# A transformer layer on eight cores: TensorE turns five chunks, and the borders of stages are passed engine by engine

## The diff under test

In the first stage TensorE turns the tiles of chunks 0, 1, 3, 5 and 7 by products with the identity into its banks, from which VectorE copies them; transposing transfers remain for chunks 2, 4 and 6. Five x tiles are loaded at the start instead of two. The key/value weights come in four pieces of whole stretches of a row, and the query weights are asked for at once instead of after a number of normalised tiles. In the second stage each engine passes the border by waits on what it needs, in head 0 or 1, not by the shared counter at its start; the rotation tables and the x chunks for the third stage are asked for in parts. The first head's operands and two pairs of gate and up tiles come in whole transfers. At the border to the fourth stage and inside it the hidden tiles come in whole transfers, and the output weights are asked for later in each block.

```diff
+            xb = [b_[:] for b_ in xb] + [qx.bitcast(F32)[:, i * D:(i + 1) * D] for i in range(3)]
+            TURNED = (0, 1, 3, 5, 7)
...
+                def foreign(n, m, own):
+                    return weave(kv(n), {0: [T(m, 0), B(m, 2)], 1: [T(m, 1), B(m, 3), ("qc", n - 1)], 2: [T(m, 2)],
+                                         3: [T(m, 3)], 4: [("xs", m)] if own else []})
...
-                ev = [(k, 0, t) for t in range(4) for k in ("L1", "L2")]
-                ev += weave(kv(0), {0: L(1, 0), 2: L(1, 1)})
-                ev += weave(q(0, 0, 1, 2), {0: L(1, 2) + [("xs", 0)]})
-                ev += [("L1", 1, 3), ("L2", 1, 3)]
+                ev = [A(0, 0), B(0, 0), A(0, 1), T(0, 0), B(0, 1), A(0, 2), T(0, 1), B(0, 2), A(0, 3), T(0, 2), B(0, 3),
+                      T(0, 3), A(1, 0), B(1, 0), A(1, 1), B(1, 1)]
+                ev += weave(kv(0), {0: [T(1, 0), A(1, 2), B(1, 2)], 1: [T(1, 1), A(1, 3), B(1, 3)], 2: [T(1, 2)],
+                                    3: [T(1, 3)]})
+                ev += weave(q(0, 0, 1, 2), {0: [("xs", 0)]})
                 ev += kv(1)
...
@@ a_sync, the transposing transfers
                 for _, n, t in kinds("L2"):
+                    if n in TURNED:
+                        continue
                     g.wait_ge(xn_done, XN[n, t])
...
@@ a_gp, the weights
-                for r in range(NRKV):
-                    cols = slice(r * 128, (r + 1) * 128)
-                    e.dma_start(out=r3(wkvd[:], NDC)[:, :, cols], in_=r3(wkvd_d, NDC)[:, :, cols]).then_inc(kvw_in, 16)
+                H = NDC * KVR // 4
+                for z in range(4):
+                    e.dma_start(out=wkvd[:, z * H:(z + 1) * H], in_=wkvd_d[:, z * H:(z + 1) * H]).then_inc(kvw_in, 16)
                 e.dma_start(out=wkr[:], in_=wkr_d).then_inc(kvw_in, 16)
-                def load_wq(z, tiles):
+                for z in range(4):
                     cols = slice(z * 384, (z + 1) * 384)
-                    g.wait_ge(xn_done, tiles)
                     e.dma_start(out=r3(wqd[:], NDC)[:, :, cols], in_=r3(wqd_d, NDC)[:, :, cols]).then_inc(qw_in[z], 16)
...
@@ a_tensor
+                    if ev_[0] == "T":
+                        _, n, t = ev_
+                        g.wait_ge(xn_done, XN[n, t])
+                        for j in range(4):
+                            k = SLOT[n, "t", 4 * t + j]
+                            g.wait_ge(freed, k - 2)
+                            for i in range(4):
+                                dc = 4 * j + i
+                                mm = e.matmul(ps_mm[k % 3][:, i * 128:(i + 1) * 128],
+                                              xn[(n * 4 + t) % 2][:, dc * 128:(dc + 1) * 128], i16[:],
+                                              start=True, stop=True)
+                            mm.then_inc(t_mm, 1)
...
@@ a_vec
+                    elif ev_[0] == "T":
+                        _, n, t = ev_
+                        place_free(g, n)
+                        for j in range(4):
+                            k = SLOT[n, "t", 4 * t + j]
+                            g.wait_ge(t_mm, TMM[n, "t", 4 * t + j])
+                            e.tensor_copy(r3(xt[n % 2][:], NDC)[:, 4 * j:4 * j + 4, t * 128:(t + 1) * 128],
+                                          r3(ps_mm[k % 3][:], 4)).then_inc(freed, 1)
...
@@ r_sync, second stage
-                e.wait_ge(stage_done, ENGINES)
-                for c in range(8):
-                    e.dma_start(out=r3(kvcn[:], NRKV)[:, :, c * 512:(c + 1) * 512],
-                                in_=r3(kvscr[c * 128:(c + 1) * 128, :], NRKV)).then_inc(kv_in, 16)
-                for h, k in HALVES:
+                for idx, (h, k) in enumerate(HALVES):
+                    if (h, k) == (2, 0):
+                        g.wait_ge(stage_done, ENGINES)
+                        g.wait_ge(kv_out, 16 * 8)
+                        for c in range(8):
+                            e.dma_start(out=r3(kvcn[:], NRKV)[:, :, c * 512:(c + 1) * 512],
+                                        in_=r3(kvscr[c * 128:(c + 1) * 128, :], NRKV)).then_inc(kv_in, 16)
...
+                    if k >= 2 and idx % 3 == 0 and xc_next < 32:
+                        c, z = xc_next // 8, xc_next % 8
+                        g.wait_ge(piece_mm, NQ)
+                        g.wait_ge(rot_out, 2 * NH)
+                        e.dma_start(out=xc[c][:, z * 1024:(z + 1) * 1024],
+                                    in_=xnscr[c * 128:(c + 1) * 128, z * 1024:(z + 1) * 1024]).then_inc(xc_in[c], 16)
+                        xc_next += 1
...
@@ r_gp, after head 8 of the second stage
-                        for part in range(8):
-                            load_head(e, 0, part)
-                            load_gu(e, 0, part)
+                        load_head_0(e)
+                        load_gu_whole(e, 0)
...
@@ r_scalar
                     if (h, k) == (0, 2):
-                        g.wait_ge(piece_mm, NQ)
-                        g.wait_ge(rot_mm, 2 * NH)
-                        g.wait_ge(rot_out, 2 * NH)
-                        for c in range(4):
-                            e.dma_start(out=xc[c], in_=xnscr[c * 128:(c + 1) * 128, :]).then_inc(xc_in[c], 16)
+                        g.wait_ge(rot_set, 4 * NH)
...
@@ b_gp, end of the third stage
+                        if u == NGU - 1:
+                            g.wait_ge(gu_mm, 2 * NGU)
+                            for j in range(4, 11):
+                                h_landed(g, 2 * (4 * j + 3))
+                                load_hdn_whole(e, 0, j)
...
-                g.wait_ge(gu_mm, 2 * NGU)
-                for j in range(4, 11):
-                    h_landed(g, 2 * (4 * j + 3))
-                    for z in range(4):
-                        load_hdn(e, 0, j, z)
...
@@ c_gp and c_scalar, fourth stage
-                        for z in range(4):
-                            load_hdn(e, 1, q - 4 - 33, z)
-                    if (q - 4) % 11 in (1, 3, 5, 6):
+                        load_hdn_whole(e, 1, q - 4 - 33)
+                    if (q - 4) % 11 in (4, 5, 6, 7):
...
+                g.wait_ge(hdn_in[10], 16)
                 e.dma_start(out=ds[:], in_=ds_d).then_inc(ds_in, 16)
                 load_oc(0)
```

More of the change, by code:

```diff
@@ L198, in build, with load_rot @@
         stg = [w1[:, 18432 + k * 1024:18432 + (k + 1) * 1024] for k in range(6)]
+        xn = [wctx.enter_context(nc.sbuf_tensor(f"xn{i}", [128, D], BF16)) for i in range(2)]
+        rp = [xn[j // 2].bitcast(F32)[:, (j % 2) * 512:(j % 2 + 1) * 512] for j in range(4)]
+        rot_early = w1.bitcast(F32)[:, 10240:12288]
+        rot_tab = {c: (rot_early[:, c * 1024:c * 1024 + 512], rot_early[:, c * 1024 + 512:(c + 1) * 1024]) for c in range(2)}
+        csq_in = sems("r_csq_in", 2)
+        def load_rot(e, c):
+            for z in range(2):
+                e.dma_start(out=rot_tab[c][z], in_=csq_d[z * 128:(z + 1) * 128, c * 512:(c + 1) * 512]).then_inc(csq_in[c // 2], 16)
         wqr_in, wupq_in, wupkv_in = sems("r_wqr_in", 4), sems("r_wupq_in", 2), sems("r_wupkv_in", 2)
@@ L241, in sched @@
                 kv = lambda n: [("job", n, ("kv", r)) for r in range(NRKV)] + [("job", n, ("kr", 0)), ("kc", n), ("ka", n)]
-                L = lambda n, *ts: [("L1", n, t) for t in ts]
+                A = lambda n, t: ("L1", n, t)
+                B = lambda n, t: ("L2", n, t)
+                T = lambda n, t: ("T", n, t)
                 def weave(jobs, at):
-                    out, j, started = [], 0, []
+                    out, j = [], 0
                     for ev_ in jobs:
@@ L248, in weave @@
                         if ev_[0] == "job":
-                            out += started + at.get(j, [])
-                            started = [("L2",) + v[1:] for v in at.get(j, []) if v[0] == "L1"]
+                            out += at.get(j, [])
                             j += 1
-                    assert not started
                     return out
[L255 to L258, removed]
-                    return weave(q(n, *range(6)) + kv(n) + q(n, *range(6, NRQ)), at)
@@ new lines, in sched @@
+                ev += weave(kv(0), {0: [T(1, 0), A(1, 2), B(1, 2)], 1: [T(1, 1), A(1, 3), B(1, 3)], 2: [T(1, 2)],
+                                    3: [T(1, 3)]})
+                ev += weave(q(0, 0, 1, 2), {0: [("xs", 0)]})
+                ev += kv(1)
+                ev += weave(q(0, *range(3, NRQ)), {1: [("xs", 1)], 3: [A(2, 0)], 4: [B(2, 0)], 6: [A(2, 1)], 7: [B(2, 1)]})
+                ev += weave(q(1, *range(NRQ)), {0: [A(2, 2)], 1: [("qc", 0), B(2, 2)], 2: [A(2, 3)], 3: [B(2, 3)],
+                                                5: [A(3, 0)], 6: [B(3, 0)], 8: [A(3, 1)], 9: [B(3, 1)], 10: [A(3, 2)],
+                                                11: [A(3, 3)]})
@@ L281, in build @@
             ADD = rank([(n,) + j for _, n, j in kinds("job") if j[0] != "kr" and j[1] > 0])
-            RING = [(n,) + j for _, n, j in kinds("job") if j[0] != "kv"]
```

(149 more changed lines are left out.)

56 lines of the change are left out of this document (25 added, 31 removed).

## What the kernel has to compute

```python
xn = _layernorm(x)
q_c  = _rms_norm(xn @ wq_down.T, q_norm_w)        # 2048 -> 1536
kv_c = _rms_norm(xn @ wkv_down.T, kv_norm_w)      # 2048 -> 512
q_nope, q_pe = q_c @ wq_up.T, rope(q_c @ wq_rope.T)
k_nope, v = split(kv_c @ wkv_up.T)
k_rope = rope(xn @ wk_rope.T)                     # one for all heads
s = softmax(causal(q @ k.T * scale)) @ v @ wo.T
g = silu(((silu(xn @ gate_w.T * gate_s)) * (xn @ up_w.T * up_s)) @ down_w.T * down_s)
return x + s * g
```

## The kernel as it stood

| | before |
|---|---|
| time, median of 3 runs | 3974.12 us (3946.23 to 4390.86) |
| profiled execution: its time | 3939.68 us |
| profiled execution: span of the slowest core | 3938.1 us |
| spans of the eight cores | 3903.5 to 3938.1 us |
| TensorE busy | 3630.7 us, 92% of the span |
| VectorE, ScalarE, GpSimd busy | 1733.2, 1129.7, 930.8 us |
| TensorE busy in 0 to 200 us / 200 to 600 us | 61.2 / 336.7 us |
| granted TensorE clock, 0 to 100 us; 250 to 550 us in steps of 50 us | 1.00; 0.92, 0.94, 0.90, 0.90, 0.90, 0.91 |
| TensorE busy in 800 to 1100 us | 260.8 us |
| TensorE busy in 3100 to 3150 us | 28.2 us |

### One profiled run, no edit

How to read it: one execution, slowest core, us unless ns; L and a number is a source line. 1 busy time by engine, 2 the same in 40 slices (tenths; PEclk the granted TensorE clock), 3 DMA queues, 4 the chain that set the end, 5 groups by cost and what they waited for, 6 DMA issues and landing times.

```text
span 3938.1 us, 61894 instructions; the slowest of 8 cores (3903.5 to 3938.1 us)
## 1 busy us (share of the span) xinstructions
PE 3630.7 (92%) x22064; PEld 1877.7 (48%) x22064; DVE 1733.2 (44%) x3218; ACT 1129.7 (29%) x1504; POOL 930.8 (24%) x1547
## 2 busy tenths in 40 slices
PE   1488789988999999999999999999999799999999
PEld 0143334456655555555555555555554344444444
DVE  2244432222366666666666666666655111111111
ACT  1133210022244444444444444444443000000000
POOL 1132221202033333333233332333332200120000
PEclk9798899999999999999999999999999899999999
DMA  9965663376589988999899898989989766796664
GB/s 148 126 150 150 158 154 84 73 217 179 147 138 142 137 138 137 146 139 138 125 147 148 139 142 132 143 145 139 139 137 142 212 120 117 137 256 116 118 118 91
DMA packets 864476, 557.50 MB, mean 142 GB/s; under 512 B 712880, under 2 KB 774576, under 8 KB 858160
## 3 DMA queue, kind: packets, MB, share of 16 engines
q1 hardware_dynamic: 720720, 235.69, 35.8%
q0 software_dynamic: 126608, 245.44, 35.1%
q10 hardware_dynamic: 16848, 72.40, 6.4%
HBM read 409.69 MB, written 107.48 MB: 131 GB/s over the span
## 4 chain that ended last, share of the span: by engine, by line
PE 84%; DMA 8%; DVE 3%; ACT 2%; SPq 1%; issue 1%; POOL 1%; ACTq 0%; DVEq 0%; POOLq 0%
PE ps_g L1044 15%; PE ps_u L1044 15%; PE bk L1211 15%; PE ps_s L1009 6%; PE ps_o L1029 6%; PE ps_s L1012 6%; PE bk L1223 6%; PE ps_p L716 4%; PE ps_mm L399 3%; DMA xt<-xn 3%; PE ps_p L729 2%; PE ps_p L722 2%; PE ps_r L699 2%; PE ps_kv L399 2%; SPq L317 1%
## 5 line engine op out<-in xcount | busy, mean ns | idle before, releaser
L1121 ACT ACTIVATE pp<-ps_s,bia,scq 128x1024 bf16<-128x1024 f32 (+3 forms) x640 | 689.6, 1078 | 975.9 <-DVE bia L1073 566.4
L1067 DVE TENSOR_REDUCE nmx<-ps_s 128x1 f32<-128x1024 f32 (+3 forms) x640 | 678.4, 1060 | 504.3 <-PE ps_s L1012 294.1
L1044 PE MATMUL ps_g<-qx,gu 128*128 128x512 bf16 x2112 | 481.4, 381 | 8.4 <-DVE tg L1096 4.9
L1044 PE MATMUL ps_u<-qx,gu 128*128 128x512 bf16 x2112 | 477.1, 379 | 0.0
L944 POOL TENSOR_SCALAR ost<-oacc,linv 128x128 bf16<-128x128 f32 x256 | 154.3, 603 | 956.6 <-DVE linv L1090 947.6
L1009 PE MATMUL ps_s<-hd 128*128 128x512 bf16 (+3 forms) x1280 | 339.9, 347 | 33.7 <-ACT pp L1121 33.6
L1029 PE MATMUL ps_o<-hd,pt 128*128 128x129 bf16 x4352 | 356.1, 220 | 3.5 <-DMA pt<-pp 2.1
L1211 PE MATMUL bk<-dw,qx 128*128 128x512 bf16 x1536 | 335.6, 381 | 21.8 <-DMA dw<-downP 21.8
L1012 PE MATMUL ps_s<-kro,hd 128*128 128x512 bf16 (+3 forms) x1280 | 341.0, 348 | 0.0
L1029 PEld LDWEIGHTS ps_o<-hd,pt 128*128 128x128 bf16 x4352 | 292.3, 98 | 94.4 <-issue 5.2
L1044 PEld LDWEIGHTS ps_g<-qx,gu 128*128 128x128 bf16 x2112 | 202.1, 98 | 230.8 <-issue 14.6
(11 more groups left out here) (112 smaller groups left out, 4211.2 us busy)
## 6 DMA issues: line engine op xcount, KB each, us to landing
dw<-downP POOLq DMA_DIRECT2D x88, 512.0 KB, 5.9
xb<-xk ACTq DMA_DIRECT2D x32, 1024.0 KB, 6.8
gu<-gateP POOLq DMA_DIRECT2D x176, 128.0 KB, 4.8
gu<-upP POOLq DMA_DIRECT2D x176, 128.0 KB, 5.1
hscr<-hst POOLq DMA_DIRECT2D x88, 256.0 KB, 2.5
vscr<-stv SPq DMA_DIRECT2D x64, 264.0 KB, 2.7
hd<-vscr POOLq DMA_DIRECT2D x128, 132.0 KB, 5.1
kscr<-w SPq DMA_DIRECT2D x64, 256.0 KB, 3.3
```

The source lines that it names most:

```text
L1044: mm = e.matmul(bk[:], W[:, dc * 128:(dc + 1) * 128], xc[hf][:, dc * 512:(dc + 1) * 512], start=(dc == 0), stop=(dc == NDC - 1))
L1067: e.tensor_reduce(nmx[n % 8][:], r3(ps_s[n % 2][:], 2)[:, :, 0:w], AX.XY, ALU.max, negate=True)._wait_ge(sc_done, n + 1).then_inc(max_set, 1)
L1121: e.activation(r3(pp[n % NP][:, 0:2 * w], 2), r3(ps_s[n % 2][:], 2)[:, :, 0:w], AF.Exp, bias=bia[n % 8][:], scale=scq[:, i:i + 1])._wait_g ...
```

## On the chip

Run time went down by 3.0%.

The changed kernel takes 3842.51 us (median of 4, 3840.24 to 3844.85), the kernel before 3963.29 us (median of 3, 3946.23 to 3974.12): 121 us less, a ratio of 0.970, 95% interval 0.966 to 0.974. Executions in which the cores of a die ran at a lower clock than the others are left out of every comparison here, while the 3974.12 us ahead of the prediction is a median that counts one of them (4390.86 us). The full change was not run beside them.

A forecast was written before the change was run, and what follows sets the result against it. Where the change acts, TensorE was taken as bound by what is handed to it, not its products. 69 + 15 - 19 + 42 + 14 = 121 us off 3974 gave 3853, rounded to 3850 us, range 3785 to 3910.

The forecast's parts named there:

- The opening gives 69 us: First stage: first product at about 60 us, later hole of 58.77 us cut to about 10 us; 69 us together.
- The later waits give 15 us: First stage, later chunks: 15 of 21.9 us of waits for transposes go, as TensorE turns three of six chunks.
- the turning costs 19: First stage: 320 turning products at about 98 ns cost 31 us; 19 us count, the rest falls into idle time.
- A clock that falls less often gives 14 us: TensorE, 250 to 550 us: clock granted at about 0.91 costs some 27 us; filled holes give back half, 14 us.
- The borders give 42 us: Key/value projections: single waits of 15.7 and 15.4 us go; last stage's start: half of 21.8 us; 42 us.
- The base: Whole kernel: 3974 us, the time before the change from which the forecast subtracted 121 us.
- The way to a slower kernel that the forecast named: Opening: query weights crowd out x tiles, turning's copies hold up three shared banks by 100 us; about 4060 us; slower 0.05.

## Afterwards

### Why the prediction came out right

The main cause of the measured gain is that the first two chunks no longer wait for transposing transfers: with these two chunks turned by TensorE, in the changed order of events, and nothing else of the change, the kernel took 3865.23 us against 3923.84 us (58.6 us less, 42 to 78 by the interval), and the second chunk's products started at 99.17 us instead of 169.41 us. The second cause is the borders: with them alone, and the second stage's weights asked for as late as before, the kernel took 3892.0 us against 3923.84 us (31.8 us less, 21 to 48). Together these are 90 us, near the 94.8 us between the traces of before and after. What the order of events does alone is not shown; with it and the new loads, but no turning, the second chunk started at 141.81 us, so at least 36 of the 63 us that it gained need the turning.

The forecast was 3850 us and 121 us less; measured were 3842.51 us and, against 3963.29 us, 121 us less. The place of the main gain was foreseen. That the two figures of 121 us agree is luck, as the terms show.

- *The opening gives 69 us.* Right in place, near in size. The second chunk's key/value products start 63.4 us sooner with the whole change (169.41 to 106.00 us), 70.2 us with the two chunks alone. That the first key/value product comes at about 60 us was near too: 65.02 us. The forecast named the transfers as what is freed, and the runs bear that out: with all the new loads but no turning, the second chunk came at 141.81 us; with the turning and the old loads, at 105.08 us. The transposes of these two chunks had a median of 18.9 us from issue to landing before, one x tile of twice the bytes 9.1 us (kernel before, 0 to 185 us: number, KB each where given, median us to landing):

```profile
xb<-xk ACTq DMA_DIRECT2D x10, 1024.0 KB, 9.1
...
xt<-xn SPq DMA_TRANSPOSE x8, 18.9
```

- *The Trainium skill bears on this step:* its page "VectorE: DVE Perf Modes", section "The three transpose paths", gives 390 ns for a 128 x 128 block on TensorE and 1309 ns by the transfer engines. In this kernel a tile is 16 such blocks. Spread over them, a transfer's time from issue to landing is 1181 ns a block in the crowded opening (18.9 us a tile), near the Trainium skill's 1309 ns. From 185 to 470 us it is 588 ns (9.4 us a tile), and 294 ns in the last chunk where the second stage's weights are asked for only behind its tiles (4.7 us a tile), less than a quarter of that figure. On TensorE the twelve products that run back to back take 69 ns each, and VectorE's copy of four blocks 683 ns, together 240 ns a block, under the Trainium skill's 390 ns. So a block's transfer took about five times as long as its turning in the opening and two and a half times as long later; that the turning gained nothing there is told not by these figures but by the waits, next.
- *The later waits give 15 us, the turning costs 19.* Together this was to cost 4 us; it cost about 18. The products were sized nearly right: the 192 of the later chunks took 16.4 us against 19. The step that failed is the 15 us. The waits for transfers (21.9 us) went, but TensorE now waits 31.7 us at the turning products of the later chunks until VectorE has emptied one of the three banks that they share with other jobs. From the second chunk's first product to the end of the stage TensorE stood 53.2 us before and 55.0 us after: the holes were not filled but exchanged. With only the first two chunks turned the kernel took 3841.61 and 3841.99 us, against 3840.24 to 3844.85 us with all five, and the stage ended 1.7 us later. Groups of TensorE in that stretch (number, busy us, mean ns, idle us before and what ended it), the first of the kernel before, the others of the changed one:

```profile
L399 PE MATMUL ps_mm<-xt,w 128*128 128x512 bf16 x720 | 166.3, 395 | 29.9 <-DMA xt<-xn 21.9 <-DVE qx L453 8.0
...
L449 PE MATMUL ps_mm<-xt,w 128*128 128x512 bf16 x721 | 161.8, 385 | 13.9 <-DVE qx L512 13.9
...
L428 PE MATMUL ps_mm<-i,xn 128*128 128x128 bf16 x192 | 16.4, 227 | 31.7 <-DVE qx L512 16.1 <-DVE xt L502 15.6
```

- *A clock that falls less often gives 14 us.* Mis-sized: it gave about 6. The products other than the turning took 343.7 us of TensorE in the first stage before and 337.3 us after. From 200 to 450 us the granted clock of the changed kernel (the column before the last two, which are the DMA share and GB/s) still falls:

```profile
200.00:250.00 50.00, 40.83 (x223) 20.21 (x222) 27.92 (x46) 12.86 (x16) 10.27 (x10) 0.93 0.32 121
250.00:300.00 50.00, 44.81 (x196) 19.45 (x194) 27.68 (x48) 17.82 (x21) 10.72 (x9) 0.93 0.55 142
300.00:350.00 50.00, 37.72 (x207) 18.67 (x206) 28.96 (x50) 12.67 (x17) 9.44 (x8) 0.90 0.36 132
350.00:400.00 50.00, 44.79 (x202) 19.84 (x201) 29.55 (x49) 15.66 (x19) 12.54 (x11) 0.99 0.60 150
400.00:450.00 50.00, 36.74 (x197) 17.82 (x195) 26.41 (x52) 15.42 (x19) 13.29 (x14) 0.87 0.64 122
```

  TensorE is busy 36.74 to 44.79 of each 50 us here, and was 37.31 to 49.33 from 250 to 500 us before. The forecast also took the low clock for lost time throughout. In the kernel before it was 0.50 (1.2 of 2.4 GHz) from 115 to 172 us, but TensorE stood until 169.41 us, and what that cost is 15.62 instead of 13.98 us for the 64 products behind the hole. So the first stage gave 54.9 us between the traces where the forecast's terms for it (69 + 15 - 19 + 14) make 79.
- *The borders give 42 us.* The sum came out near by parts that were not foreseen. The two waits of 15.7 and 15.4 us in the key/value projections went, but new short ones of 5.6 and 3.4 us came, and that part of the second stage gained 25.3 us. The start of the stage gained 9.7 us, of which the forecast had nothing: a wait of 7.5 us for VectorE is gone there, and the 24 products behind it take 5.34 instead of 7.58 us. The last stage gave 7.1 us instead of 11, and the third took 2.2 more: 39.9 us between the traces. The borders alone, timed, gave 31.8 us.
- *The base.* 121 us were taken from 3974 us, where the median of the executions compared is 3963.29 us and the profiled one, from which the terms were read, took 3939.68. Between the traces the gain is 94.8 us, 26 less than the sum of terms. The base was 34 us too high for the terms and the terms 26 us too large, so that the forecast time misses by 8 us only: luck. Beside executions of before that took 3924 to 3940 us (median 3934.3), the two variants that undo only the loads or only the later turning took 3842 to 3848 us, 86 to 93 us less. Why before took 3946 to 3974 us beside the full change stays open.

The way to a slower kernel that the forecast named was that query weights, asked for at once, crowd out the x tiles. It is partly there: the turning starts at 43.82 us with them asked for at once and at 21.77 us with the old loads, though what is late is not an x tile but a constant of 2 KB (last section). It costs nothing at the end, because the second chunk starts at the same time in both (106.00 and 105.08 us).

### What to carry to other kernels

Ask of a transposing transfer what else is on the transfer engines while it runs: in the crowded opening, where a tile's transfer took 18.9 us, TensorE's turning was worth 59 us; in the later part of the same stage, where it took 9.4 us, nothing could be told from it. A prefetch moved forward is not free either: look at which transfer on the path then shares the engines. Here the borders alone gained 0.4% with the second stage's weights asked for one chunk earlier, and 0.9% without that. With two chunks turned and the early prefetch, the last chunk waited 19.8 us for its transposes; whether the late prefetch would pay there was not run.

### What the runs showed of the hardware that was not expected

A transposing transfer slowed more than plain ones when others ran. In the kernel before, the same tile took 18.9 us (median of 8, about 8 to 42) from issue to landing in the opening and 9.4 us from 185 to 470 us, an x tile 9.1 and 6.6 us. In the last chunk, with the borders alone, it took 16.4 us (median of 4) beside the second stage's weights and 4.7 us when they were asked for behind its tiles. For much of this time SyncE was still issuing: its instruction for one transpose took a median of 11.0 us in the opening, 6.0 us from 185 to 470 us and 2.1 us in that last chunk without the weights.

The Trainium skill, page "Advanced Engine Details and Errata", section "X-Bar Transpose (TRN2)", says that "TRN2 transpose DMAs are as fast as regular DMAs"; the opening does not agree: 0.52 MB in 18.9 us are 28 GB/s, an x tile's 1.05 MB in 9.1 us 115 GB/s. Nor do the 185 to 470 us: 56 against 159 GB/s. Without the weights beside it, 0.52 MB in 4.7 us are 112 GB/s, which comes nearer.

A tiny transfer can hold the start. In the changed kernel VectorE waits first not for an x tile, the first two of which had landed by 15.3 us, but for the five constants, as the program has it do in both kernels. The last of them, the 2 KB of a norm's weights, lands 32.5 us after its issue, with the weights and five x tiles asked for in the same first microseconds; before, it took 9.5 us. No run asked for the constants first. From VectorE's groups, 0 to 200 us, changed kernel (busy, mean ns, idle before, releaser):

```profile
L486 DVE BATCH_NORM_STATS2 st<-xb 128x6 f32<-128x512 f32 x32 | 19.7, 679 | 30.7 <-DMA kvnw_s<-kvnw 30.7
```
